# Beginning a graph kernel's dense products with the source tiles that are ready, and moving GpSimd's casts apart from normalisation

### Which function is being tuned?

```python
h = jnp.maximum(_layernorm(x), 0.0)
x = x + _L0_gnn_ref(h, adj, weight, att_weight)   # attention over neighbours, four heads
h = jnp.maximum(_layernorm(x), 0.0)
x = x + msg_norm(adj.T @ h)                       # layer 1: divided by the column sums of adj
h = jnp.maximum(_layernorm(x), 0.0)
T1 = adj @ h                                      # layer 2
x = x + h @ W[0].T + T1 @ W[1].T + (2.0 * (adj @ T1) - h) @ W[2].T
h = jnp.maximum(_layernorm(x), 0.0)
x = x + _L3_gnn_ref(h, adj, W3, a3)               # adj @ (att @ (h @ W3))
```

### What does the change do?

The layer 1 product is opened for six result tiles in six banks with the source tiles of the first three groups, and the last group's are added when its pieces are there. Both products of layer 2 do the same with three result tiles, and their tiles go round three banks. In the first of them, the last group's transpose and projection stand among the opening matmuls. DVE splits projected groups 0 and 1 before layer 1's last group, and group 2 between that group's moments and its normalisation. POOL makes its first two casts before the last rstd of layer 1, and the others wait until a normalisation is done. The last product of layer 3 gets the three banks alone.

```diff
--- before.py
+++ after.py
@@ -50,6 +50,9 @@
 HP = P // 2
 JW = CHUNKS[2][0]
 NC = len(CHUNKS)
+EARLY = T - GT
+AHEAD = 6
+WIDE = (None, (0, 1, 2), (1, 6, 0), (0, 1, 2))
 EPS = 1e-5
 TAYLOR = 11
 HALVINGS = 3
@@ -594,13 +597,20 @@
                 nc.gpsimd.tensor_copy(Ar[t % 4][:, :, :], AT[:, :, t * P:t * P + P]).then_inc(ar_even, 1)
 
             rstd_of(1)
-            rstd_of(2)
-            for t in range(0, T, 2):
-                even_tile(t, T + max(0, t - 3))
+            for q in range(NG - 1):
+                rstd_group(2, q)
+            for t in (0, 2):
+                even_tile(t, T)
+            rstd_group(2, NG - 1)
+            pool.wait_ge(h_ready, 3 * NG)
+            for t in range(4, T, 2):
+                even_tile(t, T + t - 3)
             for t in range(0, T, 2):
                 even_tile(t, 2 * T + t - 3)
-                if t % 4 == 2 and t >= 6:
-                    rstd_group(3, t // 4 - 1)
+                if t in (2 * GT, 3 * GT):
+                    rstd_group(3, t // GT - 2)
+                    pool.wait_ge(h_ready, 3 * NG + t // GT - 1)
+            rstd_group(3, NG - 2)
             def t_diagonal(q):
                 pool.wait_ge(exp3_ready, q + 1)
                 diagonal(diag3[q % 2], t3[:, slice(GT * q, GT * q + GT)], 48 + q)
@@ -783,24 +793,26 @@
 
             choose(act, 0, by_slots, over_all)
 
...
+            def first_products(turned, projected):
+
+                for t in range(T):
+                    q = t // GT
+                    if t % GT == 0:
+                        act.wait_ge(acc_used, q + 1)
+                    act.wait_ge(mm_bank, t + 1)
+                    nc.scalar.copy(accs[q % 2][:, t % GT, 0:PC],
+                                   bank[t if t < AHEAD else (t - AHEAD) % 2][:, 0:PC]).then_inc(mm_copied, 1)
+                    if t == 2 * GT - 1:
+                        turned(0)
+                    if t == 3 * GT - 1:
+                        turned(1)
+                        projected(0)
+                turned(2)
+                projected(1)
+                projected(2)
+                odd_tile(1, T)
+                turned(NG - 1)
+                projected(NG - 1)
 
             def odd_tile(t, done):
 
@@ -810,13 +822,14 @@
             def wide_products(dst, number, turned=None, projected=None):
 
                 for t in (1, 3):
-                    odd_tile(t, T * number + (0 if number != 2 else t - 3))
+                    if number != 1 or t == 3:
+                        odd_tile(t, T * number + (0 if number != 2 else t - 3))
                 for q in range(NG):
                     act.wait_ge(acc_used, NG * number + q + 1)
                     for k in range(GT):
                         t = GT * q + k
                         act.wait_ge(mm_bank, T * number + t + 1)
-                        nc.scalar.copy(dst[q % 2][:, k, 0:2 * D], bank[t % 2][:, 0:2 * D]).then_inc(mm_copied, 1)
+                        nc.scalar.copy(dst[q % 2][:, k, 0:2 * D], bank[WIDE[number][t % 3]][:, 0:2 * D]).then_inc(mm_copied, 1)
                         if k % 2 == 1 and t + 4 < T:
                             odd_tile(t + 4, T * number + t + 1)
                     if turned is not None and q >= 1:
@@ -858,7 +871,7 @@
 
             relu(NG - 1)
 
-            products(accs, 0, PC, turned_group(hTs, 1), projected2)
+            first_products(turned_group(hTs, 1), projected2)
 
             wide_products(accs, 1)
             nc.scalar.preload_act_table_set("natural_log_exp_and_others")
@@ -1114,44 +1127,60 @@
 
             choose(pe, 0, by_slots, over_all)
 
...
+            def first_part(t, b, first, end):
+
+                for kt in range(first, end):
+                    last = nc.tensor.matmul(bank[b][:, 0:PC], A[:, kt, t * P:t * P + P], pcs[:, kt, 0:PC],
+                                            start=kt == 0, stop=kt == T - 1)
+                return last
+
+            def first_product(turn, project):
+
+                pe.wait_ge(pieces_ready, NG - 1)
+                for t in range(AHEAD):
+                    first_part(t, t, 0, EARLY)
+                pe.wait_ge(pieces_ready, NG)
+                for t in range(AHEAD):
+                    first_part(t, t, EARLY, T).then_inc(mm_bank, 1)
+                for t in range(AHEAD, T):
+                    pe.wait_ge(mm_copied, t - 3 if t < AHEAD + 2 else t + 1)
+                    first_part(t, (t - AHEAD) % 2, 0, T).then_inc(mm_bank, 1)
+                    if t == 2 * GT - 1:
+                        turn(0)
+                    if t == 3 * GT - 1:
+                        turn(1)
+                        project(0)
+                turn(2)
+                project(1)
+                project(2)
+
+            def wide_part(pieces, number, t, first, end):
+
+                for kt in range(first, end):
+                    last = nc.tensor.matmul(bank[WIDE[number][t % 3]][:, 0:2 * D], Ar[t % 4][:, kt, :], pieces[:, kt, :],
+                                            start=kt == 0, stop=kt == T - 1)
+                return last
+
+            def tile_waits(number, t):
+
+                pe.wait_ge((ar_even, ar_odd)[t % 2], HT * (number - 1) + t // 2 + 1)
+                if t >= 3:
+                    pe.wait_ge(mm_copied, T * number + t)
+                else:
+                    pe.wait_ge(mm_copied, T * number + (2 if number != 2 else t))
+
+            def wide_rest(pieces, number, begun, turn=None, project=None):
 
                 pe.wait_ge(pieces_ready, NG * number + NG)
-                for q in range(NG):
-                    with pe.Fori(0, GT // 2) as g:
-                        for b in range(2):
-                            pe.wait_ge(mm_copied, T * number + GT * q + 2 * g + b + 1)
-                            for kt in range(T):
-                                last = nc.tensor.matmul(bank[b][:, 0:columns],
-                                                        adjacency[:, kt, bass.ds((GT * q + 2 * g + b) * P, P)],
-                                                        pieces[:, kt, 0:columns], start=kt == 0, stop=kt == T - 1)
-                            last.then_inc(mm_bank, 1)
-                    if turn is not None and q >= 1:
-                        turn(q - 1)
-                    if turn is not None and q >= 2:
-                        project(q - 2)
-                if turn is not None:
-                    project(NG - 2)
-                    turn(NG - 1)
-                    project(NG - 1)
-
-            def wide_product(pieces, number, turn=None, project=None):
-
-                pe.wait_ge(pieces_ready, NG * number + NG)
-                for q in range(NG):
-                    for k in range(GT):
-                        t = GT * q + k
-                        pe.wait_ge((ar_even, ar_odd)[t % 2], HT * (number - 1) + t // 2 + 1)
-                        pe.wait_ge(mm_copied, T * number + t + 1)
-                        for kt in range(T):
-                            last = nc.tensor.matmul(bank[t % 2][:, 0:2 * D], Ar[t % 4][:, kt, :], pieces[:, kt, :],
-                                                    start=kt == 0, stop=kt == T - 1)
-                        last.then_inc(mm_bank, 1)
-                    if turn is not None and q >= 1:
-                        turn(q - 1)
-                    if turn is not None and q >= 2:
-                        project(q - 2)
+                for t in range(begun):
+                    wide_part(pieces, number, t, EARLY, T).then_inc(mm_bank, 1)
+                for t in range(begun, T):
+                    tile_waits(number, t)
+                    wide_part(pieces, number, t, 0, T).then_inc(mm_bank, 1)
+                    if turn is not None and t in (2 * GT - 1, 3 * GT - 1, T - 1):
+                        turn(t // GT - 1)
+                    if turn is not None and t in (3 * GT - 1, T - 1):
+                        project(t // GT - 2)
                 if turn is not None:
                     project(NG - 2)
                     turn(NG - 1)
@@ -1191,12 +1220,27 @@
 
 
 
-            product(A, pcs, 0, PC, turn_group(2, 1), project2)
-
-            wide_product(pcs2, 1)
+            turn2 = turn_group(2, 1)
+            first_product(turn2, project2)
+            for t in (0, 2):
+                tile_waits(1, t)
+                for q in range(NG - 1):
+                    pe.wait_ge(pieces_ready, NG + q + 1)
+                    wide_part(pcs2, 1, t, GT * q, GT * q + GT)
+            turn2(NG - 1)
+            tile_waits(1, 1)
+            wide_part(pcs2, 1, 1, 0, GT)
+            project2(NG - 1)
+            wide_part(pcs2, 1, 1, GT, EARLY)
+            wide_rest(pcs2, 1, 3)
+
+            pe.wait_ge(pieces_ready, 2 * NG + NG - 1)
+            for t in range(3):
+                tile_waits(2, t)
+                wide_part(pcs1, 2, t, 0, EARLY)
             pe.wait_ge(proj_ready, T)
             pe.wait_ge(w3_ready, 1)
-            wide_product(pcs1, 2, turn_group(3, 2), project3)
```

(39 more changed lines are left out.)

### Where does the old version spend its time?

The page is one execution under the profiler, slowest core; times in us unless marked ns, Lnnn a source line. Parts: engine busy times, 40 slices in busy tenths (PEclk is TensorE's granted clock), DMA queues, the critical chain, the costliest instruction groups (busy, mean ns, idle before and its releaser), DMA issues.

```text
span 643.9 us, 14386 instructions
## 1 busy us (share of the span) xinstructions
PE 556.6 (86%) x5469; PEld 509.1 (79%) x5469; DVE 463.4 (72%) x1016; ACT 242.1 (38%) x385; POOL 92.9 (14%) x85
## 2 busy tenths in 40 slices
PE   0797589998983999589789489999999999999796
PEld 0687479998982566389788269999999999998696
DVE  3763479999995255625285869999999999999311
ACT  2699211121131123265646324333333334334263
POOL 1109400011000010234341300000000000002141
PEclk9996589899985999689889889999999999999599
DMA  7796333343410000000200012111112111100011
GB/s 288 275 358 228 105 119 143 136 166 116 152 57 1 1 1 2 0 1 1 91 2 0 3 36 91 46 46 45 45 47 86 46 45 45 45 13 2 1 34 34
DMA packets 19636, 47.46 MB, mean 74 GB/s; under 512 B 3776, under 2 KB 10880, under 8 KB 17536
## 3 DMA queue, kind: packets, MB, share of 16 engines
q1 hardware_dynamic: 18608, 46.18, 19.9%
q10 hardware_dynamic: 976, 0.59, 0.3%
HBM read 34.14 MB, written 12.62 MB: 73 GB/s over the span
## 4 chain that ended last, share of the span: by engine, by line
PE 74%; DVE 12%; ACT 6%; issue 5%; DMA 1%; POOL 1%; ACTq 0%; DVEq 0%; POOLq 0%
PE bank L1284 18%; PE bank L1148 13%; PE bank L1303 9%; PE bank L1085 7%; PE bank L1126 7%; PE bank L1292 5%; PE bank L1104 5%; PE bank L1087 2%; ACT A L681 2%; DVE h L1406 1%; ACT AT L686 1%; DMA a3B<-in_L_gnn_a 1%; DVE stats L1360 1%; PE bank L1178 1%; PE bank L964 1%
## 5 line engine op out<-in xcount | busy, mean ns | idle before, releaser
L1284 PE MATMUL bank<-ATc,denc 128*128 128x128 f32 x1024 | 121.0, 276 | 0.7 <-ACT rB L869 0.7
L1284 PEld LDWEIGHTS bank<-ATc,denc 128*128 128x128 f32 x1024 | 116.8, 192 | 2.2 <-ACT rB L869 2.0
L1148 PE MATMUL bank<-pcs,Ar 128*128 128x256 f32 x768 | 100.2, 296 | 7.1 <-DVEq L1392 3.7
L1148 PEld LDWEIGHTS bank<-pcs,Ar 128*128 128x128 f32 x768 | 99.0, 204 | 8.7 <-DVEq L1392 4.6
L919 ACT ACTIVATE yc<-bank 128x512 f32<-128x512 f32 x64 | 37.6, 588 | 136.4 <-PE bank L1292 136.4
L594 POOL CAST Ar<-AT 128x2048 fp32r<-128x2048 bf16 x24 | 46.0, 1926 | 283.0 <-PE bank L1292 209.5
L1085 PE MATMUL bank<-whp,G 128*128 128x136 bf16 x768 | 66.3, 231 | 11.3 <-DVE G L1611 5.9
L1303 PE MATMUL bank<-XW,yc 128*128 128x128 f32 x512 | 67.4, 286 | 3.9 <-DVE yc L1845 3.9
L1085 PEld LDWEIGHTS bank<-whp,G 128*128 128x128 bf16 x768 | 58.3, 103 | 12.1 <-issue 7.1
L1303 PEld LDWEIGHTS bank<-XW,yc 128*128 128x128 f32 x512 | 61.2, 196 | 7.9 <-DVE yc L1845 4.3
L1625 DVE SCALAR_TENSOR_TENSOR zc<-rows,wc,ATc 128x128 f32<-128x128 f32 (+1 forms) x192 | 53.5, 349 | 10.6 <-ACT ATc L758 7.2
(11 more groups left out here) (195 smaller groups left out, 726.8 us busy)
## 6 DMA issues: line engine op xcount, KB each, us to landing
a<-in_adj SPq DMA_DIRECT2D x16, 1024.0 KB, 5.9
kept_G<-G SPq DMA_DIRECT2D x16, 512.0 KB, 2.6
G<-kept_G SPq DMA_DIRECT2D x16, 512.0 KB, 3.6
rows<-tau SPq DMA_DIRECT2D x16, 256.0 KB, 3.1
kept_A<-ATc SPq DMA_DIRECT2D x16, 192.0 KB, 2.7
ATc<-kept_A SPq DMA_DIRECT2D x16, 192.0 KB, 2.3
out<-X SPq DMA_DIRECT2D x4, 256.0 KB, 2.2
W<-in_L_gnn_W ACTq DMA_DIRECT2D x1, 192.0 KB, 6.3
```

Source lines behind the costliest of these rows:

```text
L1148: last = nc.tensor.matmul(bank[t % 2][:, 0:2 * D], Ar[t % 4][:, kt, :], pieces[:, kt, :], start=kt == 0, stop=kt == T - 1)
L1284: nc.tensor.matmul(bank[c][:, P * k:P * k + P], denc[b][:, part, j0:j0 + P], ATc3[b][:, part, :], start=k == 0 and part == 0, stop=False, ...
```

### How fast was the old version?

| | before |
|---|---|
| time, median of 3 runs | 643.62 us (642.01 to 647.37) |
| span of the profiled execution | 643.9 us |
| PE busy | 556.6 us (86%) |
| DVE busy | 463.4 us (72%) |
| ACT busy | 242.1 us (38%) |
| POOL busy | 92.9 us (14%) |
| granted clock of PE, 200 to 207 us (PE idle) | 0.50 |
| granted clock of PE, 207 to 255 us | 0.95 |
| normalisation of four tiles (L1406) at 262.7, at 326.1 and at 356.0 us | 4.24, 4.25, 1.12 us |
| POOL casts (L594) beside them | two from 262.6 us, two from 326.1 us, none at 356.0 us |
| chain that ended last | PE 74%, DVE 12%, ACT 6%, issue 5% |

### What did the forecast say?

TensorE was taken to set the end, idling at three hand-overs until ACT, DVE and POOL made the last group's pieces. 643.6 - 9 - 5 - 4 = 625.6, rounded to 625 us, 8 times in 10 between 617 and 632.

### Did it help?

The kernel now needs 3.0% less time.

The changed kernel took 627.82 us, the median of four runs (620.71 to 632.0), against 642.82 before in the same runs: a ratio of 0.9697, 95% interval 0.9649 to 0.9745. Timed again later, beside other kernels, it took 625.99 us against 643.68, ratio 0.9682 (0.9636 to 0.9728). The forecast was 625 us within 617 to 632. The profiled execution of the first round is its longest, 632.0 us with a span of 630.3 us. The ratios are of executions within 1.5% of a kernel's fastest; 632.0 us lies beyond that, so where a reading rests on this trace, the second trace of the same kernel (628.97 us) is put beside it.

A forecast was written before the change was run, and what follows sets the result against it.

The forecast's parts named there:

- First term: Ahead of layer 1's product: opening matmuls fill TensorE's 11 us idle, less some 2 us of transpose wait; net -9 us.
- Second term: Between layer 1's and layer 2's first product: cast moved gives 3, matmuls 4.5, DVE's split costs 4; net -5 us.
- Third term: Layer 2's second product: early parts win about 1.4 us, the 2.57 us transpose wait behind a normalisation goes; net -4 us.
- The way to a slower kernel: DVE's projection waits and ACT's late casts delay the last group's chain, early products run at 0.50 clock: about 645 us.

### Why was the prediction right, and where its terms were not?

The kernel became about 3% faster mainly because TensorE no longer stands idle ahead of layer 1's product. It waited 11.1 us there for the last group's pieces, and now multiplies the three ready groups for six result tiles in that time. With that opening alone undone, the kernel took 637.7 us against 627.8 (0.989 of the kernel before, where the changed kernel took 0.970), and the stretch up to the end of this product 63.2 us against 52.4.

- **First term, 9 us won: right in size and kind.** It was forecast as 11 us of idle time less 2 us of waiting at the transpose behind tile 7. The idle time gave 10.8 us. The transpose waited 2.28 us, as worked out; the bunching of the opened tiles cost up to 4.0 us in all, as in some executions the clock fell to 0.52 behind that wait. The stretch up to the end of layer 1's product fell by 6.8 us in one trace and by 9.9 in another. Moving the transpose two tiles on took the wait away and brought the stretch to 48.5 us, and with an early rise of the clock to 47.0.
- **Second term, 5 us won: right in size, by other parts.** It was 3 us from the moved cast, 4.5 us from matmuls put into the wait, and 4 us against it from DVE's new order; that makes 3.5, and the step to 5 was low clock saved, for which no size was worked out. That the total agrees is in part luck. Measured from layer 1's last transpose to ACT's table load behind the next product, the stretch fell by 5.4 us, from 53.2 to 47.8. With the cast alone moved it was 51.9 us, with DVE's new order too 53.3, and with the opening 47.8. So the opening gave 5.5 us (clock included), the new order took 1.5, and of the first 1.3 us 1.0 is a faster pace of the matmuls that came and went between traces without regard to the edits. The cast was worth at most 0.3 us and not 3. Moved alone, in the kernel before, the cast held up two small DVE operations (0.17 us each otherwise) for 1.33 and 1.80 us, and the time stayed at 644.5 against 643.7 us. In the changed kernel the two casts fall into 7.07 us in which DVE waits for a projection, so they delay nothing there, but that wait is what DVE's new order makes. DVE's last group is normalised 13.5 us behind the transpose's mark (262.38 - 248.88) and was 12.2 us behind it before.
- **Third term, 4 us won: half of it, 2.0 us** (from the table load to layer 2's last transpose, 49.2 us before and 47.2 after). The opening won 1.0 us and not 1.4. The failed step is the other one: that the transpose's wait of 2.57 us behind a stretched normalisation would go. The normalisation did fall from 4.25 to 1.11 us, but POOL, waiting for its end, casts while DVE does the next join, and that and the residual sum rose from 0.69 to 2.42 and 2.26 us. The waits became 1.27 and 1.61 us. With POOL's old order put back in this product they were 2.82 us in one piece; with its casts cut to a sixteenth they vanished, and the stretch fell from 47.2 to 43.9 us. The casts thus cost the chain about the same wherever DVE is busy, and the move won only about 1.2 us of clock: 64 matmuls took 9.08 us behind the one wait and 7.92 behind the first of the two. That is from one trace each, and the kernel with the old order was no slower (623.1 us).
- **The way to a slower kernel** named DVE's wait for the projection, ACT's late cast and the 0.50 clock of the opening. All three are in the trace: 7.07 us of DVE idle, 2.25 us of TensorE waiting for the cast (1.28 us of it the table load), and 0.50 from 196 to 200 us. They took single microseconds of the gain. With the split moved so that DVE did not wait for that projection, the stretch fell by 1.3 us, of which 0.2 to 0.4 is the move and the rest clock; and the clock was as low, 0.50, when TensorE stood idle.
- The sum, 18 us, stands against 15.0 and 17.7 us between medians, and 14.2 and 17.3 in the traces.

What stays open: three repairs together (transpose later, split later, table load early) took 6.2 us out of these stretches in the traces, while the medians differ by 2.1 us, with intervals that overlap. Outside the stretches the fourteen traces spread over 5.8 us (477.3 to 483.1), and inside them the clock and the pace of one product move by microseconds, so a gain of this size can drown in four to six executions; that it did so here is likely and not shown. With the casts in quarters as well it was 618.15 us, 0.9574 of the kernel before. The quarters were not tried without the repairs.

### What carries over to other kernels?

Where a long accumulation waits for its last inputs, open as many results as there are free banks with the inputs that are ready; then look at what comes out bunched behind them, and move the steps that were placed for an even pace. Moving an operation of an engine that contends with another helps only if it lands where the other is idle; look for what it will meet there before counting its old price as won. If there is no such place, cut it into smaller instructions.

### What did the runs show of the hardware?

- A TENSOR_TENSOR or TENSOR_SCALAR of DVE that met a running POOL cast of 1.9 us ended only behind it, however small it was: a 128x4 TENSOR_TENSOR took 1.80 us instead of 0.17, a 128x512 one 2.42 instead of 0.69 (it ran from 316.92 to 319.34 us, the cast from 316.90 to 318.80). A 128x4 RECIPROCAL (0.18 us) and BATCH_NORM_STATS2 (0.87 us for four) beside running quarter casts took no longer. The Trainium skill ("GPSIMD Engine Reference", Specifications) says that GpSimd's SBUF interfaces are shared with VectorE and contend with instructions that have two SBUF inputs or run in a 2-port mode; the rows of TENSOR_TENSOR, which has two inputs, agree, and add that the loss is up to the rest of the other's instruction. TENSOR_SCALAR, with one, was held up too (1.33 us instead of 0.17); no row shows in which mode it ran.
- The cost of a short wait of TensorE includes the clock behind it, and that differs between executions of one kernel: behind the same 2.28 us, 64 matmuls took 11.84 us in one trace of the changed kernel and 10.72 in the other. Behind a wait of 2.25 us, 116 matmuls took 15.66 us in six traces (in the changed kernel at a granted clock of 0.70 from 302 to 306 us), and 14.17 us at 1.00 in two.
- ACT's cast began 0.02 us behind the end of its table load of 1.28 us (296.71 + 1.28, cast at 298.01).
- One thing was not settled: at a granted clock of 1.00 the full tiles of layer 2's first product came every 1.81 us in eight traces and every 1.89 us in six, with the same instructions. The changed kernel had the first pace twice, the kernel before the second; but the kernel before with the cast moved had the first, and three kernels that differ from the changed one in other places had the second, as had both with the three repairs. The edits do not sort them.
